# Four bias vectors and one scalar stored as 128 equal rows in DRAM, and the first bias issued from another queue

### What does this kernel compute?

```python
x = layernorm(x + L0(x, adj))    # L0: (adj @ (x @ W + b)) / adj.sum(-1)
x = layernorm(x + L1(x, adj))    # L1: relu((a @ x) @ kernel), rows of zeros masked
x = layernorm(x + L2(x, adj))    # L2: relu(An @ x @ kernel + bias), An the normalised adj + I
x = layernorm(x + L3(x, adj))    # L3: attention weights from x @ Wv + bv, aw and ab;
                                 #     H = sum over k of (T^k x) @ Wk[k] + bk[k]; relu(H)
```

### What was edited?

Host code stores b0 and b2 as 128 x 256, bk as 3 x 128 x 256 and ab as 128 x 1, each with its row repeated 128 times. The loads then read them like any other tile, with as many bytes written to SBUF as before. The load of b0 leaves ScalarE's queue and is issued by SyncE after xT and adj of graphs 0 and 1 and ahead of x of graph 0. The other loads keep their places.

```diff
             for g in range(SLOTS):
                 for load in (load_xT, load_adj):
                     load(g, 0, before=False)
+                if g == 1:
+                    sp.dma_start(b0_bc[:, :], b0).then_inc(b0_loaded, 16)
                 if g >= 1:
                     load_x(g - 1, 0, before=False)
...
-            sp.dma_start(ab_bc[:, :], ab.to_broadcast([P, 1])).then_inc(aw_loaded, 16)
+            sp.dma_start(ab_bc[:, :], ab).then_inc(aw_loaded, 16)
...
-            sp.dma_start(b2_bc[:, :], b2.to_broadcast([P, F])).then_inc(c_loaded, 16)
+            sp.dma_start(b2_bc[:, :], b2).then_inc(c_loaded, 16)
             for t in range(3):
-                sp.dma_start(bk_in[t], bk[:, t * F:(t + 1) * F].to_broadcast([P, F])).then_inc(c_loaded, 16)
+                sp.dma_start(bk_in[t], bk[t]).then_inc(c_loaded, 16)
...
-            act.dma_start(b0_bc[:, :], b0.to_broadcast([P, F])).then_inc(b0_loaded, 16)
...
-        "ab": np.asarray(L3_gnn_ab).reshape(1, 1), "b0": np.asarray(L0_gnn_b).reshape(1, F),
-        "b2": np.asarray(L2_gnn_bias).reshape(1, F), "bk": np.asarray(L3_gnn_bk).reshape(1, 3 * F),
+        "ab": np.broadcast_to(np.asarray(L3_gnn_ab).reshape(1, 1), (P, 1)),
+        "b0": np.broadcast_to(np.asarray(L0_gnn_b).reshape(1, F), (P, F)),
+        "b2": np.broadcast_to(np.asarray(L2_gnn_bias).reshape(1, F), (P, F)),
+        "bk": np.broadcast_to(np.asarray(L3_gnn_bk).reshape(3, 1, F), (3, P, F)),
```

### Where does the old version spend its time?

How to read it: one execution, slowest core, us unless ns; L and a number is a source line. 1 busy time by engine, 2 the same in 40 slices (tenths; PEclk the granted TensorE clock), 3 DMA queues, 4 the chain that set the end, 5 groups by cost and what they waited for, 6 DMA issues and landing times.

```text
span 551.4 us, 12273 instructions
## 1 busy us (share of the span) xinstructions
PE 531.8 (96%) x4064; PEld 506.4 (92%) x4064; DVE 496.3 (90%) x1223; ACT 414.5 (75%) x927; POOL 460.9 (84%) x574
## 2 busy tenths in 40 slices
PE   6799999999999999999999999999999999999984
PEld 6798999999999999999999999999999998999873
DVE  4998989999899888999989998998989988899887
ACT  5488788687876878677876978868787687965665
POOL 4899898989988999889989899898998889582454
PEclk9999999999999999999999999999999999999998
DMA  7644012350032301332104401224004210100004
GB/s 286 215 159 135 0 40 74 101 171 19 19 122 87 133 19 38 121 108 95 38 19 152 142 29 38 78 93 171 19 19 126 83 59 2 59 20 2 0 1 152
DMA packets 25222, 44.73 MB, mean 81 GB/s; under 512 B 3184, under 2 KB 3824, under 8 KB 25200
## 3 DMA queue, kind: packets, MB, share of 16 engines
q1 hardware_dynamic: 24912, 44.05, 24.6%
q10 hardware_dynamic: 288, 0.39, 0.2%
HBM read 36.05 MB, written 8.39 MB: 81 GB/s over the span
## 4 chain that ended last, share of the span: by engine, by line
PE 83%; DVE 11%; issue 2%; DMA 1%; POOL 1%; ACT 1%; SPq 0%; POOLq 0%; DVEq 0%
PE pair L291 37%; PE ring L281 13%; PE ring L283 12%; PE ring L282 12%; PE ring L360 2%; PE pair L282 2%; PE pair L281 2%; PE pair L283 2%; DVE stats_ L1222 2%; PE ring L384 1%; DVE ring L1304 1%; DMA xT_in<-xT_dram 1%; DVE nod_lo L1262 1%; DVE X L1310 1%; DVE X L1334 1%
## 5 line engine op out<-in xcount | busy, mean ns | idle before, releaser
L666 ACT ACTIVATE X<-X,nmr_,rstd_ 128x256 f32<-128x256 f32 x190 | 102.4, 592 | 47.5 <-POOL nmr_ L963 47.4
L946 POOL TENSOR_TENSOR rstd_<-powin_,minus_half 128x2 f32<-128x2 f32 (+1 forms) x124 | 99.3, 804 | 33.0 <-DVE nmean_ L1230 33.0
L1222 DVE BATCH_NORM_STATS2 stats_<-X 128x6 f32<-128x512 f32 x128 | 89.9, 707 | 1.2
L281 PE MATMUL ring<-adj_hi,nod_lo 128*128 128x256 f32 x256 | 73.4, 287 | 2.7 <-DVE nod_lo L1257 1.6
L281 PE MATMUL ring<-W_hi,fea_lo 128*128 128x256 f32 x256 | 72.4, 283 | 0.6
L283 PE MATMUL ring<-adj_hi,nod_hi 128*128 128x256 f32 x256 | 71.3, 278 | 0.0
L282 PE MATMUL ring<-adj_lo,nod_hi 128*128 128x256 f32 x256 | 71.3, 278 | 0.0
L282 PE MATMUL ring<-W_lo,fea_hi 128*128 128x256 f32 x256 | 71.1, 278 | 0.0
L283 PE MATMUL ring<-W_hi,fea_hi 128*128 128x256 f32 x256 | 71.1, 278 | 0.0
L583 ACT ACTIVATE fea_hi<-ring 128x512 fp32r<-128x512 f32 x96 | 56.6, 591 | 18.3 <-PE ring L283 12.4
L1214 DVE TENSOR_TENSOR fea_lo<-ring,fea_hi 128x512 fp32r<-128x512 f32 x96 | 63.9, 683 | 5.7 <-ACT fea_hi L583 5.6
(11 more groups left out here) (124 smaller groups left out, 1904.0 us busy)
## 6 DMA issues: line engine op xcount, KB each, us to landing
adj_in<-adjT_dram SPq DMA_DIRECT2D x64, 256.0 KB, 2.9
xT_in<-xT_dram SPq DMA_DIRECT2D x32, 256.0 KB, 3.6
X<-x_dram SPq DMA_DIRECT2D x32, 256.0 KB, 2.6
out_dram<-X SPq DMA_DIRECT2D x32, 256.0 KB, 2.0
P<-wk_dram SPq DMA_DIRECT2D x3, 256.0 KB, 3.7
P<-w_dram SPq DMA_DIRECT2D x2, 256.0 KB, 5.5
X<-bk_dram SPq DMA_DIRECT2D x3, 128.0 KB, 5.6
P<-w_dram ACTq DMA_DIRECT2D x1, 256.0 KB, 3.9
```

What stands on the lines that cost most here:

```text
L281: mm(o, lhs(1, t, i), rhs(0, t), start=t == 0, stop=False)
L666: half = nc.scalar.activation(nodes(target)[:, t, :], nodes(source)[:, t, :], ACT.Identity, scale=rstd[l][g][:, t:t + 1], bias=nmr[l][g][: ...
L946: tt(rstd[l][g][:, 0:n], powin[l][g][:, 0:n], minus_half[:, 0:n], ALU.pow).then_inc(rstd_ready[l], 1)
L1222: nc.vector.bn_stats(stats[l][g][:, :], by_turns(x3(g, last) if l == 3 else X[l][g])).then_inc(st_ready[l], 1)
```

### How fast was the old version?

| what | value |
|---|---|
| time, median of 3 runs | 553.63 us (552.85 to 553.96) |
| profiled execution, its own time | 553.32 us |
| its span | 551.4 us |
| PE, DVE, POOL, ACT busy | 96%, 90%, 84%, 75% |
| granted TensorE clock, mean | 0.996 of full speed |
| DMA over the span | 44.73 MB, mean 81 GB/s |
| chain that ended last | PE 83%, DVE 11%, issue 2%, DMA 1%, POOL 1%, ACT 1% |

### What did the forecast say?

It took TensorE, 96% busy, to bound the kernel, with the change acting only in the first 25 us. Of 1.3 us won on the chain, 1.2 us kept takes 553.6 to 552.4 us, between 551.5 and 553.5.

### Faster or slower?

Change in run time: -0.26%.

The changed kernel took 552.04 us (median of 22 runs, 550.63 to 553.56) against 553.38 us before (22 runs, 552.46 to 554.10): 1.34 us less, ratio 0.9974 with a 95% interval of 0.9968 to 0.9981. Its profiled execution took 552.23 us with a span of 550.3 us.

The account below looks back on a forecast made before the run.

Parts of the forecast that it names:

- the lost transfer time: Slow stretch from 4.5 to about 6.3 us: some 1.3 us of it is the broadcast's reading of one DRAM row.
- xT of graph 1 would land 1.7 us earlier and x of graph 0 at least 1.0 us earlier: First loads: with distinct rows and b0 behind xT and adj of graph 1, both land earlier by about these amounts.
- the low part of h of graph 0 would follow at about 9.5 us: First layer's start: released by its high part instead of starting at 10.81 us, a gain of 1.3 us on the chain.
- the 1.79 us of that addition: x plus b0 of graph 0, begun at 9.10 us before the change; the low part of h could only follow it.
- 1.2 us of 1.3 as kept to the end: VectorE, nearly without gaps to the end of the first layer, should keep most of the 1.3 us: 1.2 us.
- faster b2 and bk loads: Loads of b2 and bk: being faster gains nothing, since ScalarE did not wait for them.
- Its strongest way to the other side: b0's load: 1 KB packets, not one row, cut the rate; time stays at 553.6 us; no chance of its own given.

### Why was the prediction right?

The prediction was 552.4 us, between 551.5 and 553.5; the changed kernel took 552.04 us. The main cause of the 1.34 us is that 128 partitions no longer read b0 from one DRAM row. While b0 was read so, the core's DMA moved 100 to 180 GB/s from 4.5 to 6.0 us in place of about 400, and xT of graph 1 and x of graph 0 landed 1.8 and 1.4 us later than in the changed kernel, in the first ten microseconds, when the chain hangs on loads. With b0 stored as 128 rows, and its load left in its old queue and place, the rate stayed at 361 to 402 GB/s in that stretch, and the sums after the first aggregation started at 11.81 us instead of 13.29. With the load moved to the new place but still reading one row, the rate fell to 107 to 129 GB/s there, and the kernel was no faster (ratio 1.0006, 0.9992 to 1.0021). In time, rows for b0 alone gave 0.9984 (0.9964 to 1.0003), which is not clear of nothing, and 0.9978 (0.9962 to 0.9994) with a longer warm-up of TensorE, which alone changed the kernel before by nothing (1.0001). The whole change gave 0.9974 (0.9968 to 0.9981) and, in a second set of runs, 0.9969 (0.9960 to 0.9978). Why reading one row is so slow, no run here shows.

Point by point:

- The prediction held that the lost transfer time was about 1.3 us. Between 4.5 and 6.5 us the kernel before moved 0.5 x (180 + 100 + 135 + 236) = 326 KB, the changed one 0.5 x (410 + 414 + 381 + 406) = 806 KB. The difference of 480 KB is 1.2 us at 400 GB/s. Right. (Its own figures, a slow stretch of 1.8 us less 0.33 us for b0's bytes, give 1.5 us; it did not say what it took off.)
- It held that xT of graph 1 would land 1.7 us earlier and x of graph 0 at least 1.0 us earlier. They landed 1.8 us (7.6 to 5.8) and 1.4 us (9.0 to 7.6) earlier. Right.
- It held that the low part of h of graph 0 would follow at about 9.5 us in place of 10.81, released by the high part, which gave its gain of 1.3 us. In the second of the changed kernel's two profiles, with the first products at the higher TensorE clock, it started at 9.53 us, but what released it was the addition of b0 to x, recorded from 8.39 to 9.61 us; the high part was done at 8.61 + 0.60 = 9.21 us. In the changed kernel's first profile the high part was the releaser, but only at 10.27 us, since the products ran at 1.2 GHz. The number was right, the releaser was not.
- It counted the 1.79 us of that addition, before the change, as time that the earlier loads would take away, and named no other cause for its length. But x was there at 8.98 us. VectorE's addition, with both inputs in SBUF, came 0.05 us after GpSimd had begun to read SBUF, and ended 0.56 us after GpSimd was done:
```profile
9.05 1.28 POOL L934 TENSOR_TENSOR adj_lo<-adj_in,adj_hi 128x512 fp32r<-128x512 f32 x1 [0.54 <-ACT adj_hi L583]
```
  So 1.79 - 0.68 = 1.1 us of it was a wait for GpSimd, with 0.68 us the length of the same addition undisturbed. The earlier load let the addition start ahead of that GpSimd instruction; after, it waited only 0.5 us, for another one. So of the 1.28 us by which the low part of h came earlier (10.81 to 9.53), 0.71 us was the earlier start of the addition (9.10 to 8.39) and 0.57 us its shorter run (1.79 to 1.22). The earlier xT of graph 1 was not won whole either: its low part, just ahead of the addition on VectorE, now ran beside a GpSimd instruction of 6.56 to 7.91 us and took 1.43 us instead of 0.72:
```profile
7.03 1.43 DVE L1322 TENSOR_TENSOR xT_lo<-xT_in,xT_hi 128x512 fp32r<-128x512 f32 x1 [0.26 <-ACT xT_hi L585]
```
  The Trainium skill ("SBUF — State Buffer", section "SBUF: two separate sides") says that a VectorE instruction with two SBUF inputs and a GpSimd instruction that reads SBUF block each other for the whole of whichever began first; these rows agree.
- It put 1.2 us of 1.3 as kept to the end; the medians differ by 1.34 us. The single profiled executions of the changed kernel do not show it so. In the first profile of the changed kernel 0.37 us was won at the first store (111.55 and 111.18 us), and 538.77 - 537.70 = 1.07 us at the last eight; about 0.6 us of that came in the last iteration from an instruction that the change does not touch. In the kernel before it took 1.1 us longer, beside GpSimd reading SBUF. The two timelines, before first:
```profile
529.76 1.80 DVE L1240 TENSOR_TENSOR alpha_lo<-tmp,alpha_hi 128x512 fp32r<-128x512 f32 x1 [1.22 <-ACT alpha_hi L583]
```
```profile
529.31 0.69 DVE L1241 TENSOR_TENSOR alpha_lo<-tmp,alpha_hi 128x512 fp32r<-128x512 f32 x1 [1.22 <-ACT alpha_hi L585]
```
  In its second profile 1.29 us was won at the sums and 0.74 us was left at the first store, since near 40 us a 128 x 4 subtraction took 0.70 instead of 0.15 us while GpSimd was reading; the last iteration again went without the long instruction, and 1.26 us was won at the last eight stores. That instruction was long in six of the eight profiled executions, among them the changed kernel with the longer warm-up, and short in just these two: that they end near 1.2 us is partly luck. The step itself is borne out where b0 alone had rows in the old place: 1.48 us at the sums, 1.49 us at the first store and, with the instruction long as before, 1.17 us at the last eight.
- It held that faster b2 and bk loads would gain nothing. In neither trace did ScalarE or VectorE wait for them; the bk loads landed after 4.2 us instead of 5.6, and nobody was waiting. Reading them from one row was slow too: while their packets ran, the lowest half-microsecond was at 64 to 158 GB/s in the five profiled executions that read them from one row, and at 234 to 338 in the three that read stored rows. What their rows alone bring in time was not run.
- Its strongest way to the other side, that small pieces of 1 KB are slow and not the single row, fell: b0's 128 pieces stayed 1 KB and the rate stayed near 400 GB/s.

Still open is whether the new place, once b0 has rows, adds something: rows alone stand at 0.9978 to 0.9984, the whole change at 0.9969 to 0.9974, and the intervals overlap. The first layer's rows show no gain from the place: at the higher clock the sums started at 11.81 us with the rows alone and at 12.00 us with the whole change. Place without rows gives nothing.

### What carries over to other kernels?

A small broadcast load can cost far more than its bytes (here 480 KB of lost transfer for 128 KB) when it reads one DRAM row for all partitions and stands ahead of loads that the first stage waits for: look for a stretch where the rate falls and small packets run, and ask what is queued behind it. Storing the row 128 times in DRAM costs nothing in bytes written to SBUF and took the stretch away here; moving the load only moved it. Judge a gain of a microsecond by the medians of many runs beside the first stage's rows, since one profiled execution can gain or lose half a microsecond elsewhere by which of two engines comes first.

### What did the runs show of the hardware?

Reading one 1 KB row for 128 partitions held the core's DMA to 100 to 180, 107 to 129 and 68 to 109 GB/s for 1.5 us in three profiled executions, from either queue; the DMA engines' busy share was 0.35 to 0.53 in the first two and 0.61 to 0.64 in the third. While 128 stored rows of 1 KB were read, the rate was 375 to 412 GB/s, by windows of half a microsecond, in the five others.

TensorE's clock at the start differed between executions of the same kernel. In the first profile of the changed kernel the 20 warm-up transposes took 4.53 us, TensorE then paused for about 0.7 us, and matmuls of 256 columns started 0.21 us apart (256 columns at 1.2 GHz) until 10.5 us; then they started 0.12 us apart (the level of 2.4 GHz). In the second profile the transposes took 4.21 us, a pause of 1.2 us followed, and the first products were 0.12 us apart at once. The window rows show a granted clock of 1.00 in all of these stretches, so the level was read here from the matmuls' spacing; the trace's own records of the granted clock begin, at the full level, only at 10.54 us in the first profile and at 5.27 us in the second, and the rows read 1.00 where there is no record. The execution with b0 from one row in the new place started like the first profile: 4.53 us of transposes, products 0.21 us apart, and clock records from 10.55 us. The slow start put the first aggregation at 11.34 us instead of 10.27. The Trainium skill ("TensorE: Matmul & The Clock Gate", Part 1, section "What's actually happening") says that the number of slow matmuls at the start varies from run to run of one kernel; the two profiles agree. A longer warm-up did not measurably change the median.
